# Rounding the scaled rows to 16 bits on GpSimd instead of ScalarE

### Which function is being tuned?

```python
def _layernorm(x, axis=-1, eps=1e-05):
    m = jnp.mean(x, axis=axis, keepdims=True)
    v = jnp.var(x, axis=axis, keepdims=True)
    return (x - m) / jnp.sqrt(v + eps)
...
    flat_x = x.reshape(-1, D)
    gate = jax.nn.softmax(flat_x @ w_gate.T, axis=-1)
    topk_scores, topk_idx = jax.lax.top_k(gate, TOP_K)
    cw = (jax.nn.one_hot(topk_idx, N_EXPERTS, dtype=flat_x.dtype) * topk_scores[..., None]).sum(axis=1)
    h = jax.nn.gelu(jnp.einsum('td,edh->teh', flat_x, W1) + b1, approximate=False)
    y = jnp.einsum('teh,ehd->ted', h, W2) + b2
    out = jnp.einsum('ted,te->td', y, cw)
...
    h = h + _L0_ffn_ref(_layernorm(h, axis=-1), L0_ffn_w_gate, L0_ffn_W1, L0_ffn_b1, L0_ffn_W2, L0_ffn_b2)
```

### Which lines change?

The loop that rounds the 19 scaled triples moves from ScalarE's program to GpSimd's, as a `tensor_copy` per triple behind the last normalization step of the earlier stage. The semaphores between the engines keep their names and counts.

```diff
+            for k in range(TRIPLES2):
+                pool.wait_ge(S["x64_ready"], k + 1)
+                nc.gpsimd.tensor_copy(X16[:, 3 * k:3 * k + 3, 0, :], x64[k % 3].rearrange("p (s d) -> p s d", d=D))\
+                    .then_inc(S["xhi_ready"], 1)
+
             def gather(k):
...
-            def rows_high(k):
-                act.wait_ge(S["x64_ready"], k + 1)
-                nc.scalar.activation(X16[:, 3 * k:3 * k + 3, 0, :], x64[k % 3].rearrange("p (s d) -> p s d", d=D), ACT.Copy)\
-                    .then_inc(S["xhi_ready"], 1)
-
             rows3 = rows[0:TOKENS, 0:D].rearrange("(j p) d -> p j d", p=P)
             std_group(0)
             std_group(1)
-            rows_high(0)
-            rows_high(1)
             for k in range(TRIPLES2):
                 if k == 3:
                     std_group(2)
-                if k + 2 < TRIPLES2:
-                    rows_high(k + 2)
                 gate_copy(k)
```

### What does the profiler show before the change?

One profiled execution on the slowest core, in us unless ns is written; L12 is line 12 of the kernel. 1 busy time (PEld: TensorE's weight loads), 2 busy tenths in 40 slices (PEclk: granted clock), 3 DMA queues, 4 the chain that ended last, 5 costly groups with the idle time before them and its releaser, 6 DMA issues.

```text
span 1050.8 us, 27114 instructions
## 1 busy us (share of the span) xinstructions
PE 910.5 (87%) x8357; PEld 784.0 (75%) x8358; DVE 676.4 (64%) x1721; ACT 393.0 (37%) x760; POOL 468.3 (45%) x404
## 2 busy tenths in 40 slices
PE   6997759917444899999999999999999999999994
PEld 4765549917322788888888888888888888888884
DVE  8997443799699565656666565655556464655552
ACT  1115886639410443434334342323323232323320
POOL 6655440000001265655656555554545555554543
PEclk9999989957555899999999999999999999999997
DMA  8950000084650455555655554444444434444432
GB/s 233 204 110 1 1 1 3 2 285 137 194 125 5 98 128 120 121 125 111 133 118 127 119 120 85 72 77 76 69 81 68 80 67 78 72 71 81 68 64 31
DMA packets 128337, 98.80 MB, mean 94 GB/s; under 512 B 84026, under 2 KB 116289, under 8 KB 128161
## 3 DMA queue, kind: packets, MB, share of 16 engines
q0 software_dynamic: 26448, 39.21, 22.3%
q1 hardware_dynamic: 78140, 43.30, 16.3%
q10 hardware_dynamic: 23704, 15.72, 5.2%
HBM read 48.92 MB, written 32.49 MB: 77 GB/s over the span
## 4 chain that ended last, share of the span: by engine, by line
PE 70%; DVE 18%; issue 4%; POOL 4%; ACT 2%; DMA 1%; DVEq 0%; POOLq 0%; SPq 0%; ACTq 0%
PE PS L1257 11%; PE PS L1259 11%; PE PS L1258 11%; PE PS L1274 10%; PE PS L1272 10%; PE PS L1273 10%; PE PS L1188 3%; POOL std_all L391 1%; PE PS L1135 1%; DVE stats_all L826 1%; DVE arena L984 1%; DVE arena L797 1%; DVE arena L981 1%; POOL ring_arena L405 1%; ACT arena L557 1%
## 5 line engine op out<-in xcount | busy, mean ns | idle before, releaser
L608 ACT ACTIVATE arena<-PS,b_sb 128x256 f32<-128x256 f32 x512 | 214.9, 471 | 436.2 <-PE PS L1259 425.3
L443 POOL DMA_INDIRECT out_rows<-arena,sid x128 | 240.6, 1879 | 285.3 <-DVE arena L1073 252.9
L1257 PE MATMUL PS<-arena 128*128 128x256 f16 x1024 | 280.3, 274 | 31.5 <-DMA arena<-arena 18.4
L1258 PE MATMUL PS<-arena 128*128 128x256 f16 x1024 | 280.0, 273 | 0.0
L1259 PE MATMUL PS<-arena 128*128 128x256 f16 x1024 | 280.0, 273 | 0.0
L1272 PE MATMUL PS<-arena 128*128 x1024 | 279.1, 273 | 0.0
L1273 PE MATMUL PS<-arena 128*128 x1024 | 279.1, 273 | 0.0
L1274 PE MATMUL PS<-arena 128*128 x1024 | 279.1, 273 | 0.0
L429 POOL DMA_INDIRECT arena<-rows,sid x128 | 140.6, 1099 | 222.7 <-DVEq L1021 181.0
L1065 DVE SCALAR_TENSOR_TENSOR arena<-PS,arena 128x512 f32<-128x512 f32 x64 | 44.3, 692 | 243.5 <-issue 229.5
L1052 DVE TENSOR_TENSOR arena<-arena 128x512 f16<-128x512 f32 x256 | 177.3, 693 | 8.8
(11 more groups left out here) (220 smaller groups left out, 946.2 us busy)
## 6 DMA issues: line engine op xcount, KB each, us to landing
ring_arena<-in_wts SPq DMA_DIRECT2D x28, 512.0 KB, 3.7
out_rows<-arena ACTq DMA_DIRECT2D x1, 7296.0 KB, 23.6
arena<-in_xP SPq DMA_DIRECT2D x18, 384.0 KB, 9.9
rows<-arena ACTq DMA_DIRECT2D x1, 3840.0 KB, 13.3
rows<-arena ACTq DMA_DIRECT2D x1, 2304.0 KB, 8.7
arena<-in_wts SPq DMA_DIRECT2D x4, 512.0 KB, 5.5
arena<-rows,sid POOLq DMA_INDIRECT x128, 2.8
arena<-arena SPq DMA_TRANSPOSE x128
```

What stands on the lines that cost most here:

```text
L443: pool.indirect_dma_start(out, bass.IndirectOffsetOnAxis(ap=sid[:, c:c + 1], axis=0), ys[k % 2][:, D * u:D * (u + 1)], None, compute_op=AL ...
L608: nc.scalar.activation(hg[q][:, 256 * c:256 * (c + 1)], bank(2 + q, 256, 256 * c), ACT.Gelu, bias=b1_sb[:, bass.ds(e * FCH + (2 * q + c), 1)],
L1257: t.matmul(dst, hi, xhi[s][:, 256 * c:256 * (c + 1)], start=c == 0, stop=False)
L1258: t.matmul(dst, hi, xlo[s][:, 256 * c:256 * (c + 1)], start=False, stop=False)
```

### What were the times without the change?

| | before |
|---|---|
| median of 3 runs | 1054.96 us (1051.91 to 1055.54) |
| the profiled execution's own time | 1052.84 us |
| its span | 1050.8 us |
| PE busy | 910.5 us (87%) |
| DVE busy | 676.4 us (64%) |
| ACT busy | 393.0 us (37%) |
| POOL busy | 468.3 us (45%) |
| row stage, first scaling to last gate product | 221.2 to 272 us |

### Faster or slower?

The edit cost 0.58% of the run time.

| | before | after |
|---|---|---|
| median | 1053.47 us (8 runs, 1050.7 to 1055.54) | 1059.8 us (8 runs, 1056.46 to 1060.77) |
| ratio, 95% interval | | 1.0058 [1.0041, 1.0074] |
| the profiled execution's span | 1050.8 us | 1058.8 us |
| first scaling to the start of the routing's first maximum | 221.19 to 272.26: 51.1 us | 222.13 to 279.08: 57.0 us |

The kernel became slower by 6.3 us at the median. In the two traces the row stage is 5.9 us longer, which is nearly all of it; the spans differ by 8.0 us, the rest of which lies ahead of the stage (0.9 us) and behind it (1.2 us) and is smaller than the scatter of one kernel's runs.

A forecast was written before the change was run, and what follows sets the result against it. ScalarE bounds the later row stage; freed of rounding, VectorE's 1.84 us per triple would set the pace. Seven periods save 1.5 us, the last PSUM copies perhaps 0.4, about 1.7 us in all: 1053.3 us, range 1050.0 to 1060.5.

The forecast's parts named there:

- ScalarE is full in the later part of the row stage: Row stage from 237 us on: ScalarE busy 18.00 of 18.00 us; moving the rounding leaves it only each triple's PSUM copy.
- VectorE, when it doesn't wait, needs 1.84 us per triple: Row stage: VectorE's scaling starts repeat after 1.84 us when not waiting, 2.07 us once ScalarE's rounding comes late.
- A one-input copy of 768 columns takes about 0.82 us: GpSimd's rounding copy: 207 + 614 ns, assuming each input costs half of the two-input 1.6 ns a column.
- the saving: Row stage: seven periods at 1.84 us save 14.38 - 12.88 = 1.5 us; about 1.7 us in all with the last copies.
- The strongest way to the other side: Row stage: 1.43 us copy and subtraction exclude each other, triples 2.3 us or more, near 1061 us; slower overall had chance 0.22.
- The last PSUM copies no longer queue: End of the row stage: ScalarE's last PSUM copies no longer wait behind roundings, saving perhaps 0.4 us more.

### Why was the prediction wrong?

The main cause: **in this kernel GpSimd's copy and VectorE's scaling exclude each other, and the copy falls exactly beside the scaling.** In the changed kernel the first scaling behind a subtraction takes 0.91 us instead of 0.40 wherever it meets a copy, and a triple lasts 2.34 us where it had lasted 1.84 to 2.07. The median went from 1053.47 to 1059.8 us. A copy on GpSimd that nobody reads, with the rounding left on ScalarE, gave 1060.1 us: the price is the copy's presence beside the scaling, not its result.

- *ScalarE is full in the later part of the row stage, and the change frees it.* Right: it went from 18.00 to 10.00 us of an 18 us stretch.
- *VectorE, when it doesn't wait, needs 1.84 us per triple and would set the pace.* It does set the pace, but at 2.34 us: the 1.84 us were read where GpSimd was idle, and the held scaling adds 0.51 us.
- *A one-input copy of 768 columns takes about 0.82 us.* Right: with the scaling in a form that the copy didn't hold, the one copy that met no subtraction took 0.82 us. Doubling the columns of the unread copy added 0.64 us, or 0.83 ns a column, so half of the two-input rate of 1.6 ns, which the prediction had assumed, came out as well.
- *That fits under the next triple's scaling (1.05 us), so the saving stands.* **This is the step that failed.** It took for granted that the copy and the scaling can overlap, and put the price of running them together at nothing without a reason. The copy first waits for the subtraction; then the scaling waits for the copy, 0.51 us in each triple that has one. An unread copy of twice the columns held the scaling 0.64 us longer, and that kernel took 1071.4 us. With the scaling in another form (three pieces of 83 columns to one run of 249, 0.53 us each), none was held, and the kernel took 1057.59 us with GpSimd rounding and 1057.88 us with ScalarE rounding.
- *The strongest way to the other side: a copy at the two-input rate (1.43 us) that excludes the subtraction, near 1061 us.* The exclusion of the subtraction is there, and the time and the triple of 2.3 us came close, but by luck, since the road was another: the trace's 1.49 us for a copy is 0.7 to 0.8 us of waiting for the subtraction and about as much work, and what cost time was the scaling, which the prediction had left free.
- *The last PSUM copies no longer queue, perhaps 0.4 us.* Not there: from the end of the last subtraction to the routing's first maximum it took 272.26 - 268.34 = 3.92 us before and 279.08 - 275.12 = 3.96 us after. In both kernels the last PSUM copy starts within 0.1 us of the end of TensorE's last transposes (269.85 us before, 276.73 us after), so ScalarE's queue did not set this end. (The prediction's parts, 1.5 and 0.4 us, add up to 1.9 us; its total of about 1.7 us counts half of the 0.4.)

The sum, from the traces (VectorE's scaling and subtraction, first before, then after; busy us, mean ns | idle time ahead of them):

```profile
L860 DVE TENSOR_SCALAR arena<-arena,mv_all,std_all 128x256 f32<-128x256 f32 x57 | 20.0, 408 | 0.1
L868 DVE TENSOR_TENSOR arena<-arena 128x768 f16<-128x768 f32 x19 | 18.2, 956 | 2.3 <-ACT arena L557 1.1
```

```profile
L856 DVE TENSOR_SCALAR arena<-arena,mv_all,std_all 128x256 f32<-128x256 f32 x57 | 27.9, 544 | 0.1
L864 DVE TENSOR_TENSOR arena<-arena 128x768 f16<-128x768 f32 x19 | 18.0, 946 | 0.7 <-POOL arena L422 0.7
```

The scalings' busy time rose by 7.9 us; a multiplication of 30 columns that met a copy was held too and adds 0.26; VectorE's idle time ahead of the subtractions fell by 1.6 us, and the subtractions by 0.2 us. That makes about 6.4 us; the stage is 5.9 us longer. The remaining 0.5 us was not split further.

The Trainium skill, "SBUF — State Buffer", section "Who interferes with whom", describes a pair of SBUF ports that VectorE and GpSimd share: "Whoever issues first gets the shared pair for the whole instruction; the other **fully blocks**". Against a GpSimd operation that reads SBUF, the on-chip memory, it counts two-input operations on SBUF among those that want the pair, and also one-input operations in a mode that uses two ports. The traces agree on both: the copy behind the subtraction (1.49 against 0.82 us), a subtraction behind an unread copy (1.45 against 0.95 us) and the scaling behind the copy (0.91 against 0.40 us). The Trainium skill, "VectorE: DVE Perf Modes", section "What auto-detection actually checks", says when the engine takes that mode: one source and the destination in SBUF, with outermost sizes both even or equal. The runs agree: scalings of 256 columns to 256 were held, those of 3 pieces to 249 columns were not. The prediction drew on the first page for the subtraction only.

### What carries over to other kernels?

Before work is moved to an idle GpSimd, list what VectorE does at those moments. Here a GpSimd copy within SBUF held the scaling (0.91 instead of 0.40 us), a multiplication of 30 columns (0.44 instead of 0.18 us) and, where it came first, the two-input subtraction (1.45 instead of 0.95 us), while the reciprocal was not held (0.33 against 0.34 us). A free-running pace read while GpSimd was idle is no bound for the new arrangement. In the trace the loss doesn't show as idle time but as single instructions of a group that are longer than their neighbours, so compare the maximum with the median.

### What did the runs show of the hardware?

- The scaling takes 402 ns for 256 columns, and 525 ns for 249 when it reads them in three pieces. The difference of 123 ns is close to half of the columns at the 1.04 ns a column that VectorE's two-input operations show (693 ns for 512 columns, 959 ns for 768: 266 ns for 256). So the scaling seems to take two columns at a time in its usual form, though its length, most of which is a fixed part of about 0.27 us, gives no hint of it.
- Where GpSimd and VectorE want the same access, a GpSimd record includes its wait: a copy is told as 1.49 us of which the work is some 0.7 to 0.8 us. VectorE's records include theirs in the same way (0.91 us for a scaling of 0.40 us).
